# Transforms in y two channel groups later, the row sums' product between their last two pairs

**Profile.** The page is one execution under the profiler, slowest core; times in us unless marked ns, Lnnn a source line. Parts: engine busy times, 40 slices in busy tenths (PEclk is TensorE's granted clock), DMA queues, the critical chain, the costliest instruction groups (busy, mean ns, idle before and its releaser), DMA issues. The chain is left out here.

```text
span 7619.1 us, 203737 instructions
## 1 busy us (share of the span) xinstructions
PE 5910.6 (78%) x84496; PEld 5152.8 (68%) x84496; DVE 5217.5 (68%) x8747; ACT 3417.7 (45%) x4761; POOL 1808.6 (24%) x675
## 2 busy tenths in 40 slices
PE   0018888888888888888832777787778499999999
PEld 0017778777777777777732666676667488888888
DVE  8946555555655565555589999999999555555555
ACT  0014444445444444444412676677677333333333
POOL 4712211212212222112102445445444000000000
PEclk9989999999999999999976999999999799999999
DMA  8745455554555555555401443343343355666654
GB/s 349 319 94 108 83 95 98 99 100 90 87 100 103 94 105 87 91 98 103 86 24 59 155 157 142 150 157 146 146 157 146 112 166 166 174 174 172 172 168 143
DMA packets 925164, 1004.58 MB, mean 132 GB/s; under 512 B 65071, under 2 KB 903343, under 8 KB 903471
## 3 DMA queue, kind: packets, MB, share of 16 engines
q1 hardware_dynamic: 924334, 992.40, 49.5%
HBM read 587.44 MB, written 404.82 MB: 130 GB/s over the span
## 5 line engine op out<-in xcount | busy, mean ns | idle before, releaser
L809 POOL TENSOR_TENSOR X<-raw_x,X 128x2048 f16<-128x2048 f32 x192 | 686.2, 3574 | 2617.3 <-ACT raw_x L933 2617.3
L850 PE MATMUL psV<-ws,X 128*128 128x96 f16 x24768 | 1099.7, 208 | 199.9 <-issue 89.0
L850 PEld LDWEIGHTS psV<-ws,X 128*128 128x128 f16 x24768 | 1090.2, 99 | 208.2 <-issue 96.1
L1485 PEld LDWEIGHTS psX<-HL,SB 128*128 128x128 f16 x24384 | 792.5, 100 | 339.4 <-issue 311.7
L1485 PE MATMUL psX<-HL,SB 128*128 128x64 f16 x24384 | 820.2, 196 | 225.2 <-DVE SB L1305 182.8
L945 ACT ACTIVATE halves<-psV 128x480 f32<-128x480 f32 (+2 forms) x544 | 312.7, 575 | 1124.7 <-PE psV L850 800.2
L1419 POOL TENSOR_TENSOR V<-D,rstd 128x1024 f32<-128x1024 f32 x256 | 556.7, 2175 | 908.8 <-DVE SB L1305 908.8
L719 DVE TENSOR_TENSOR U<-psV,halves 128x480 f32<-128x480 f32 (+1 forms) x576 | 503.5, 964 | 389.1 <-ACT halves L945 389.1
L1696 PEld LDWEIGHTS psB<-inv,Zr 128*128 128x128 f32 x4096 | 618.1, 191 | 52.6
L1451 PE MATMUL psG<-T,bd 128*128 128x64 f16 x12288 | 421.7, 198 | 276.5 <-DVE bd L1287 152.2
L1696 PE MATMUL psB<-inv,Zr 128*128 128x128 f32 x4096 | 622.1, 274 | 0.0
(11 more groups left out here) (283 smaller groups left out, 9903.2 us busy)
## 6 DMA issues: line engine op xcount, KB each, us to landing
raw_x<-in_x SPq DMA_DIRECT2D x1248, 128.0 KB, 5.1
x_in<-in_x SPq DMA_DIRECT2D x32, 4096.0 KB, 12.4
coef<-U SPq DMA_DIRECT2D x128, 1024.0 KB, 9.2
D<-coef SPq DMA_DIRECT2D x64, 2048.0 KB, 12.9
coef<-D SPq DMA_DIRECT2D x64, 2048.0 KB, 8.2
G<-coef SPq DMA_DIRECT2D x128, 1024.0 KB, 10.7
out<-O SPq DMA_DIRECT2D x128, 1024.0 KB, 4.4
raw_x<-in_x SPq DMA_DIRECT2D x160, 48.0 KB, 2.1
```

What stands on the lines that cost most here:

```text
L809: pool.tensor_tensor(Xs[1][:, j0:j1, 1:W + 1], raw_x[:, c % 2, 0:j1 - j0], Xs[0][:, j0:j1, 1:W + 1], ALU.subtract).then_inc(normed, 1)
L850: mm = pe.matmul(out[:, (j - j0) * NO:(j - j0 + 1) * NO], Xs[xr][:, j, h * P + dx:h * P + dx + P], ws[wr][:, dx], start=(t + dx == 0), sto ...
L1485: mm = pe.matmul(acc[:, :, b], S[:, p, 2 * (HEADS * (f % 2) + b) + q], column(moving[r][q], b), start=(q + t == 0), stop=(q + t == 3))
```

**Timings so far.**

| what | value |
|---|---|
| time, median of 3 runs | 7615.78 us (7609.06 to 7622.63) |
| the profiled execution: its own time, its span | 7621.01 us, 7619.1 us |
| mean granted clock of TensorE | 0.936 of full speed |
| busy: TensorE (matmul), VectorE, ScalarE, GpSimd | 78%, 68%, 45%, 24% of the span |
| pixel conversions' subtraction, GpSimd L809 | 192 of 3574 ns in the mean |
| row products, TensorE L850 | 24768 matmuls, 1099.7 us busy |
| transforms in x, TensorE L865 | 4096 matmuls, 526.1 us busy |
| transforms in y, TensorE L878 | 1024 matmuls, 552.5 us busy |
| poles in y, TensorE L892 | 4096 matmuls, 511.3 us busy |

**Reference program.**

```python
# layer 0: 3x3 convolution, kernel mixed per sample by attention
x = x + _L0_conv_ref(_gn(x), weight, attn_w1, attn_b1, attn_w2, attn_b2)
# layer 1: pole-residue operator in the frequency domain
x = x + _L1_conv_ref(_gn(x), ty, tx, pole1, pole2, residue)

def _L1_conv_ref(x, ...):          # complex poles, 4 in y and 4 in x
    alpha = jnp.fft.fft2(x, axes=(-2, -1))
    A = 1.0 / (omega1[:, None, None, None] - weights_pole1[None])
    Bm = 1.0 / (omega2[:, None, None, None] - weights_pole2[None])
    S = jnp.einsum('ikpq,oikp,xikq->oxik', weights_residue, A, Bm)
    output_residue1 = jnp.einsum('biox,oxik->bkox', alpha, S)
    C = jnp.einsum('biox,oikp->bikpx', alpha, A)
    D = jnp.einsum('bikpx,xikq->bikpq', C, Bm)
    output_residue2 = jnp.einsum('bikpq,ikpq->bkpq', D, weights_residue)
    x1 = jnp.fft.ifft2(output_residue1, s=(Ny, Nx), axes=(-2, -1)).real
    ...                            # x2 from output_residue2 by exponentials
    return x1 + x2 / Nx / Ny
```

**Patch.**

`LAG_Y` goes from 4 to 6: TensorE does six groups in x before the first in y, instead of four. `SUM_AT` goes from 8 to 13, which puts the row sums' product behind `wave_y` of group 6 and ahead of that of group 7. The pole products begin at step 13 instead of 9, behind all transforms in y. The first of them takes the upper half of the frequencies in x first, and waits for the corrected column only ahead of the lower half. ScalarE takes the square root ahead of its last eviction of `wave_y` instead of ahead of group 5's. The conversions of the next sample's chunks 2 to 5 stood behind each `wave_y`; now those of chunks 2 and 3 stand behind `wave_x` of groups 1, 2, 5 and 6, and those of chunks 4 and 5 behind `pole_y` of groups 0, 1, 3 and 4.

```diff
--- before.py
+++ after.py
@@ -476,8 +476,8 @@
 
 GROUPS = [(JB * g, min(JB * g + JB, NJ)) for g in range(-(-NJ // JB))]
 NGR = len(GROUPS)
-LAG_Y, LAG_E, LAG_M = 4, 9, 10
-SUM_AT = NG
+LAG_Y, LAG_E, LAG_M = 6, 13, 14
+SUM_AT = NG + LAG_Y - 1
 STAT_ROWS = (0, GROUPS[4][1] * RO, H)
 NSTAT = len(STAT_ROWS) - 1
 
@@ -882,12 +882,12 @@
                         pe.matmul(psS[:, 32:32 + C], dft_y[:, 0], zc[:], start=True, stop=True).then_inc(col_filled, 1)
                     elif kind == "pole_y":
                         f = FILL[kind, g, h]
-                        if g == 0:
-                            pe.wait_ge(col_ok, n + 1)
                         pe.wait_ge(c_emptied, FILLS * n + 2 + FILL["wave_y", g, 1] + 1)
                         pe.wait_ge(c_emptied, FILLS * n + f + 1)
-                        for i in range(2):
-                            for tx in range(2):
+                        for tx in (1, 0):
+                            if g == 0 and tx == 0:
+                                pe.wait_ge(col_ok, n + 1)
+                            for i in range(2):
                                 for t in range(2):
                                     mm = pe.matmul(psC[:, f % 2, 256 * i + P * tx:256 * i + P * (tx + 1)],
                                                    Cc[:, t, 2 * g + i, tx * P:(tx + 1) * P], tab_y[:, t, 2 * g + i], start=(t == 0), stop=(t == 1))
@@ -953,11 +953,13 @@
                 for kind, g, h in ORDER:
                     if kind == "wave_x":
                         half(n, s, NGR + g, 512)
+                        if not last and (kind, g, h) in NORM_AFTER:
+                            norm(n + 1, *divmod(NORM_AFTER.index((kind, g, h)), 2))
                     if kind not in ("wave_y", "pole_y"):
                         continue
                     f = FILL[kind, g, h]
                     if kind == "wave_y":
-                        if (g, h) == (NG - 3, 0):
+                        if (g, h) == (NG - 1, 1):
                             act.wait_ge(var_ok, n + 1)
                             act.activation(sm[:, 5], sm[:, 3], ACT.Sqrt).then_inc(rooted, 1)
                         if h == 0:
@@ -984,7 +986,8 @@
 
 
 
-NORM_AFTER = tuple(("rows", q, 0) for q in range(3, 7)) + tuple(("wave_y", g, 1) for g in range(NG))
+NORM_AFTER = tuple(("rows", q, 0) for q in range(3, 7)) + tuple(
+    (kind, g, 0) for kind, steps in (("wave_x", (1, 2, 5, 6)), ("pole_y", (0, 1, 3, 4))) for g in steps)
 assert len(NORM_AFTER) == 2 * len(CHUNKS) and all(3 + 2 * c >= chunk_end(c) - 1 for c in range(2))
 PRE_LINKS = 6
 DVE_LINKS = 27
```

**Effect.** The kernel now needs 3.4% less time.

| | before | after |
|---|---|---|
| time, median of 3 runs | 7615.78 us | 7350.97 us (7350.13 to 7364.72) |
| ratio to before, 95% interval | | 0.9658 (0.9636 to 0.968) |
| the profiled execution's span | 7619.1 us | 7349.2 us |
| mean granted clock of TensorE | 0.936 | 0.946 |
| one sample: first transform in x to the last pole product | 65.0 us | 55.0 us |

The last two lines are means of the samples between 1000 and 3000 us, from the timelines' starts and ends. Transforms and poles became 10.0 us shorter, the rows 2.0 us longer: 8.0 us a sample, 256 us in 32 samples, against 264.8 us measured.

A forecast was written before the change was run, and what follows sets the result against it. The prediction took TensorE to set the pace in a sample's transforms. Gains of 13.2 us less 2.8 us leave 10.4 us a sample, 333 us in 32: 7615.8 to 7283 us, taken as 7275, range 7195 to 7370 us.

The forecast's parts named there:

- its net gain for transforms and poles: Transforms and poles: 13.2 us a sample gained, 2.8 us given back, net 10.4 us, 333 us in 32 samples.
- the stall should vanish, and with it the low clock: At the row sums' product TensorE's 7.4 us wait vanishes, and 5.8 us behind it: together 13.2 us a sample.
- The share of the low clock and of the short wait for the last conversion: Behind the row sums' product, 12.30 us hold 6.5 us of work at full clock, so 5.8 us go.
- ScalarE sets the pace of four pairs, 2.8 us given back: Pairs in x lacking transforms in y: ScalarE needs 2.7 us against about 2.0, so 2.8 us a sample lost.
- The rival, conversions on TensorE's path (7735 us): All eight conversions, 2.11 us each, fall on TensorE's path: 16.9 us lost against 13.2 gained; slower, chance 0.02.

**Why the prediction was right, and which term it lacked.**

The prediction said 7275 us (its sum 7283), 7195 to 7370, faster with 0.96; the kernel went from 7615.78 to 7350.97 us. Direction and mechanism were right: TensorE's wait for the row sums and the low clock behind it are gone. The sum had no term for the row products, which lost 2.0 us a sample, 64 us in 32 samples; with it, 7283 becomes 7347 us. That its net gain for transforms and poles, 10.4 us a sample, came so near the measured 10.0 is in part luck: two of its terms were each too large by 1.7 to 1.8 us, one for a gain and one for a loss.

**The main cause.** TensorE waited 7.4 us in each sample for the product of the row sums, because VectorE's statistics ended that late, and worked on at a low granted clock for the next 12.3 us (0.81 in the mean of 19 samples, a mix of its levels of 1.2 and 2.4 GHz). Now six transforms in y stand between the last pair in x and the product, where it was one. The wait is gone, and behind the last pair the clock reads 1.00 in every sample looked at. With the product alone put back behind the second transform in y the wait returned with 3.0 us a sample, the granted clock behind it fell in 12 of 19 samples (to 0.79 over 14.3 us in the one read), and the kernel took 7496.9 us: 146 us of the 265 us belong to the product's place.

**The step "the stall should vanish, and with it the low clock".** It did. The share of the low clock and of the short wait for the last conversion, 5.8 of the next 12.30 us, was too large: it was read from a sample at 0.64, the lowest. The same working, 12.30 us less the busy time multiplied by the clock, gives 3.0 to 5.8 us in 19 samples, 4.1 in the mean. What the prediction did not see is that half of the wait was no work: one VectorE operation on 8 numbers per partition took 3.90 us in each sample, held up by a subtraction of pixels on GpSimd that started 0.06 us earlier and ended with it. With the conversions of pixels in their new places it takes 0.17 us; with the old places put back into the changed kernel it took 3.91 us again. That is why the wait came back with only 3.0 us, and why the new places have a share in the gain of their own. How large it is remains open: the new places in the old order of TensorE were not run.

**The step "ScalarE sets the pace of four pairs, 2.8 us given back".** The kind was right, the size too high: the gaps behind pairs and ahead of the transforms in y went from 0.5 to 1.5 us a sample, 1.0 us given back. Less moved than the prediction said, too: it counted six transforms in y held back behind the last pair and none left between the pairs. The timelines show seven behind the last pair, where five stood already, and one left between the pairs, where it was three: TensorE does seven groups in x before the first in y, where it did five. With the transforms in y begun two groups earlier and the rest as changed, the kernel took 7312.7 us, and transforms and poles 1.9 us a sample less: holding them back costs, it does not pay. What the gain needs is work behind the last pair for longer than the statistics take (5.4 us), and four transforms in y, 7.5 us, were enough.

**The rival, conversions on TensorE's path (7735 us).** It did not come about: TensorE does not wait for ScalarE at the poles. The old places would have brought a time near it in another way: with the conversions back behind each transform in y the changed kernel took 7768.3 us. ScalarE then sets the pace of the block of transforms in y, and stands still for 6.4 us in a sample because chunk 4's pixels are not there: the buffer holds two chunks, and the load waits for GpSimd. So the new order needs the new places of the conversions.

**The term that was missing: TensorE's code.** The row products waited 53.8 us in 19 samples before (2.8 us a sample), and 100.8 us in some 21 after (4.8 us), without a semaphore that would explain it. After, there are two places. One lies within the nine matmuls that add up half a row, behind the eighth (188 matmuls, of which 180 are the first two groups of five rows), where the program waits for nothing; the other is the turn of the loop. Each comes once in two samples; the turn took 3 to 5 us before and takes 6 to 8 us after. In the 7.1 us of one such gap, the transfers that the DMA queues show:

```profile
DMA packets 1146, 1.07 MB, mean 150 GB/s; under 512 B 126, under 2 KB 1144, under 8 KB 1144
...
q1 hardware_dynamic: 1144, 1.04, 112.8%
q8 instruction: 1, 0.02, 1.4%
q14 instruction: 1, 0.01, 0.8%
```

Two packets of instructions pass among 1144 of the data queue, which fills all 16 DMA engines. In the first 3.5 us of the gap there is none; the one on q8, of 16 KB, passes between 2090.9 and 2092.6 us, and TensorE goes on at 2094.40:

```profile
q1 hardware_dynamic: 259, 0.23, 104.2%
q8 instruction: 1, 0.02, 5.8%
```

So it is in all seven traces, of the two kernels and of the five experiments: each wait of the row products of more than 0.4 us between 800 and 3500 us that no semaphore explains (205 in all) ends 1.2 to 2.3 us behind the end of such a packet. At the turn the packet starts 0.3 us behind the start of the gap before and 3.2 us behind it after, in the mean of 13 turns.

The loads of the next sample's pixels begin earlier against the end of the poles, since all transforms in y, and with them the stores of their results that the loads follow, now come ahead of all pole products: at the turn of the loop the stores start 17.2 us ahead of the poles' end before (1992.4 against 2009.6 us) and 21.1 us after (2066.2 against 2087.3 us). The loads on SyncE's queue there, before and then after:

```profile
2007.58 10.48 SPq L609 DMA_DIRECT2D raw_x<-in_x  x16
```

```profile
2081.52 8.29 SPq L609 DMA_DIRECT2D raw_x<-in_x  x16
```

So 2.0 us of loads stood ahead of the code before, and 5.8 us after. With an eighth of these loads' packets, which leaves out part of the result, the kernel took 7228.2 us, the packet started with the gap at the turn, the turn cost 2.7 us and the gap in the rows was gone: without most of these packets ahead of the code the kernel is 123 us faster, and the waits themselves are 3.4 us a sample shorter, some 110 us in 32. With the loads held until the first rows were done, the gap at the turn fell to 2.7 us, but another one of 2 to 4 us came up where the loads then stood, and the kernel took 7361.5 us. In both runs the gap follows the packets, so it is not the loop's branch alone; the 2.7 us that stay at the turn are what is left without these packets.

The Trainium skill's page "Runtime: NRT & Kernel Launch" (Instruction fetch mechanics) says that each engine fetches its code by DMA while it runs, mostly hidden, and that a taken branch out of the fetched pages makes it wait. The 2.7 us at the turn agree; that the turn leaves the fetched pages is not shown by a run. "Mostly hidden" does not hold beside full DMA engines: 2.2 to 3.7 us were lost within straight code.

**What to carry to other kernels.**

Ahead of a small product that needs a reduction over everything, put work that lasts longer than the reduction takes (here 7.5 us against 5.4), and no more: each further step held back took the filling from another stage. When such a wait shows, look for an operation in its chain that is far too long for its size, and at what the engine next to it does then. And count, when work is moved, which loads move with it: TensorE's code comes through the same DMA engines.

**What was not expected of the hardware.**

- An operation on 128x8 numbers took 3.90 us beside a GpSimd instruction of 3.94 us, in 19 of 19 samples, and 0.17 us in the changed kernel, where none ran beside it.
- TensorE stood still 6 to 8 us at a loop's turn with the DMA engines full of loads, 2.7 us with an eighth of their packets, and 2.2 to 3.7 us in straight code. Each of these waits ended 1.2 to 2.3 us behind a 16 KB packet of the queue of instructions.
